# Chunked cross attention: the score matmuls on diagonal quarters of TensorE's array

## What was changed

Each score matmul becomes two. The first takes rows (partitions) 0 to 63 of q's and k's tiles and writes output partitions 0 to 63, the second rows 64 to 127 and output partitions 64 to 127; each names its place in the array, (0, 0) or (64, 64). Both write the same columns of the same bank. The moving columns stay 128, the sums are the same, and the quarters of q's tile that hold zeros are no longer read. All else, the transfers that fill q's tile too, stays as it was.

```diff
                         for g in range(G):
                             dst = s_bank[r % 2][:, (c * G + g) * P:(c * G + g + 1) * P]
                             for k, (a, b) in enumerate(((HI, HI), (HI, LO), (LO, HI))):
-                                ins = nc.tensor.matmul(
-                                    dst, q_sb[v % 2][:, g, a, chunk % 4, :, chunk // 4],
-                                    k_sb[v % 2][:, g, b, :, chunk * CHUNK:(chunk + 1) * CHUNK],
-                                    start=False, stop=k == 2, skip_group_check=True)
+                                for up in range(2):
+                                    rows = slice(64 * up, 64 * up + 64)
+                                    ins = nc.tensor.matmul(
+                                        dst[rows, :], q_sb[v % 2][rows, g, a, chunk % 4, rows, chunk // 4],
+                                        k_sb[v % 2][rows, g, b, :, chunk * CHUNK:(chunk + 1) * CHUNK],
+                                        start=False, stop=k == 2, skip_group_check=True,
+                                        tile_position=(64 * up, 64 * up))
                     ins.then_inc(scored, 1)
```

## The computation

```python
def proj(t, W, b):
    t = t.transpose(0, 2, 1) @ W.T + b
    return t.reshape(N, nc, CHUNK, H, Dh)          # CHUNK 64, H 8, Dh 32
qh, kh, vh = proj(q, Wq, bq), proj(k, Wk, bk), proj(v, Wv, bv)   # q = k = v = ctx
scores = jnp.einsum('bnqhd,bnkhd->bnhqk', qh, kh) * scale
scores = scores + jnp.where(km[:, :, None, None, :] > 0, 0.0, NEG)
attn = jax.nn.softmax(scores, axis=-1)
out = jnp.einsum('bnhqk,bnkhd->bnqhd', attn, vh).reshape(N, T, C)
out = (out @ W_out.T + b_out).transpose(0, 2, 1) * masks + x
mu, var = mean and variance of out over the tokens
return (out - mu) * jax.lax.rsqrt(var + EPS)
```

## The kernel as it stood

| | before |
|---|---|
| time, median of 2 runs | 1304.65 us (1303.45 to 1305.86) |
| time of the profiled execution | 1306.81 us |
| its span | 1305.0 us |
| granted TensorE clock, mean | 0.996 |
| TensorE matmuls, busy | 1266.8 us, 97% of the span, 14360 instructions |
| TensorE weight loads, busy | 1076.0 us, 82%, 14360 instructions |
| VectorE, busy | 1026.5 us, 79% |
| GpSimd, busy | 925.7 us, 71% |
| ScalarE, busy | 874.3 us, 67% |

### Profiler output for the unedited kernel

How to read it: one execution, slowest core, us unless ns; L and a number is a source line. 1 busy time by engine, 2 the same in 40 slices (tenths; PEclk the granted TensorE clock), 3 DMA queues, 4 the chain that set the end, 5 groups by cost and what they waited for, 6 DMA issues and landing times.

```text
span 1305.0 us, 36969 instructions
## 1 busy us (share of the span) xinstructions
PE 1266.8 (97%) x14360; PEld 1076.0 (82%) x14360; DVE 1026.5 (79%) x1901; ACT 874.3 (67%) x1488; POOL 925.7 (71%) x843
## 2 busy tenths in 40 slices
PE   5999999999999999999999999999999999999993
PEld 4788888888888888888888888888888888888872
DVE  4687887887887887887887887887887887887893
ACT  3666676767667576676767667576676767667663
POOL 3577777777777777776777777777777777777764
PEclk9999999999999999999999999999999999999998
DMA  3777787777868778787787868778787777868662
GB/s 105 161 166 155 158 196 156 183 177 155 212 146 209 169 167 190 160 195 160 176 177 161 207 145 208 173 165 188 157 198 161 179 174 164 214 134 210 141 163 81
DMA packets 504078, 221.60 MB, mean 170 GB/s; under 512 B 412768, under 2 KB 446560, under 8 KB 503904
## 3 DMA queue, kind: packets, MB, share of 16 engines
q1 hardware_dynamic: 503904, 219.23, 73.5%
HBM read 84.94 MB, written 33.55 MB: 91 GB/s over the span
## 4 chain that ended last, share of the span: by engine, by line
PE 95%; DVE 1%; ACT 1%; issue 1%; POOL 1%; DMA 0%; ACTq 0%; SPq 0%; POOLq 0%; DVEq 0%
PE qk_bank L705 28%; PE vy_bank L705 14%; PE o_bank L793 14%; PE vy_bank L772 14%; PE s_bank L730 13%; PE t_bank L741 8%; PE s_bank L721 4%; POOL z_sb L468 0%; DMA w_rows<-in_L_xattn_W_in_dram 0%; DVE probs L633 0%; DVE pt_lo L639 0%; ACT w_t L526 0%; PE o_bank L693 0%; ACT k_dense L555 0%; DVE y_sb L624 0%
## 5 line engine op out<-in xcount | busy, mean ns | idle before, releaser
L432 POOL TENSOR_TENSOR probs<-probs,row_inv 128x512 f32<-128x512 f32 x256 | 267.6, 1045 | 80.0 <-DVE row_inv L646 79.8
L543 ACT ACTIVATE probs<-probs 128x512 f32<-128x512 f32 x256 | 163.0, 637 | 161.6 <-DVE probs L633 161.5
L468 POOL TENSOR_TENSOR z_sb<-y_sb,x_sb 128x512 f32<-128x512 f32 x128 | 164.9, 1288 | 135.7 <-DVE y_sb L624 135.7
L458 POOL TENSOR_TENSOR ctx_lo<-ctx_raw,ctx_hi 128x512 fp32r<-128x512 f32 x128 | 162.5, 1291 | 97.7 <-ACT ctx_hi L484 97.7
L793 PEld LDWEIGHTS o_bank<-pt_hi,v_sb 128*128 128x128 f16 x4096 | 186.4, 98 | 46.6 <-issue 33.9
L793 PE MATMUL o_bank<-pt_hi,v_sb 128*128 128x64 f16 x4096 | 216.5, 194 | 5.4 <-DVE pt_lo L639 5.4
L730 PEld LDWEIGHTS s_bank<-k_sb,q_sb 128*128 128x128 f16 x3072 | 193.5, 98 | 30.2
L624 DVE SCALAR_TENSOR_TENSOR y_sb<-vy_bank,y_bias,mask 128x512 f32<-128x512 f32 x128 | 96.1, 751 | 149.5 <-PE vy_bank L705 149.4
L730 PE MATMUL s_bank<-k_sb,q_sb 128*128 128x128 f16 x3072 | 213.3, 219 | 0.0
L793 PE MATMUL o_bank<-pt_lo,v_sb 128*128 128x64 f16 x2048 | 206.2, 193 | 0.0
L639 DVE TENSOR_TENSOR pt_lo<-t_bank,pt_hi 128x512 f16<-128x512 f32 x256 | 175.1, 684 | 23.8 <-ACT pt_hi L569 23.6
(11 more groups left out here) (67 smaller groups left out, 2638.5 us busy)
## 6 DMA issues: line engine op xcount, KB each, us to landing
ctx_raw<-in_ctx_dram SPq DMA_DIRECT2D x64, 512.0 KB, 7.5
k_sb<-k_dense SPq DMA_DIRECT2D x256, 128.0 KB, 2.6
q_sb<-q_dense SPq DMA_DIRECT2D x128, 256.0 KB, 4.7
v_sb<-v_dense SPq DMA_DIRECT2D x512, 64.0 KB, 4.1
x_sb<-in_x_dram SPq DMA_DIRECT2D x64, 512.0 KB, 8.0
mask<-in_mask_Bx1x_ff_dram SPq DMA_DIRECT2D x64, 256.0 KB, 4.0
out_dram<-w_rows SPq DMA_DIRECT2D x32, 512.0 KB, 3.7
out_dram<-w_t SPq DMA_DIRECT2D x32, 512.0 KB, 6.1
```

The source lines that it names most:

```text
L432: pool.tensor_tensor(p3, p3, inv, ALU.mult).then_inc(normed, 1)
L468: pool.tensor_tensor(z_sb[:, v % UB, g, :], y_sb[:, :], x_sb[v % 2][:, g, :], ALU.add) \
L543: nc.scalar.activation(probs[r % 4][:, :], probs[r % 4][:, :], ACT.Exp).then_inc(exp_done, 1)
```

## On the chip

Run time went up by 5.3%.

| | before | after |
|---|---|---|
| time, median of 2 runs | 1304.65 us | 1374.03 us (1373.07 to 1374.98) |
| ratio to before | | 1.0534, 95% interval 1.0505 to 1.0564 |
| span of the profiled execution | 1305.0 us | 1371.3 us |
| granted TensorE clock, mean | 0.996 | 0.996 |
| matmul instructions | 14360 | 17432 |

The kernel became 5.3% slower, by 69.4 us. The forecast was 1390 us, with a range of 1315 to 1495 us.

The account below looks back on a forecast made before the run. The prediction took TensorE to bound the kernel and added 84 us for two layout changes a step to 1305 us, giving 1389 us, forecast as 1390 us. The range was 1315 to 1495 us.

Parts of the forecast that it names:

- a price for each small instruction: Rival theory in the follow-up runs: each small load and matmul costs issue or slower loads, so loss follows their number; no chance given.
- TensorE sets the end, so what the score stage gains or loses shows 256 times.: Whole kernel: TensorE, busy 97% of the span and 95% of the last chain, passes on nearly every nanosecond, 256 times.
- Nothing can be won: if the quarters run side by side, 12 pairs still want 12 x 56 ns.: Score stage: with quarters side by side, 12 pairs still take 0.67 us a step; the zeros cost no time before.
- the case of the forecast in which the quarters don't overlap at all: Score stage: 24 x 56 ns = 1.34 us a step, 172 us more, 1477 us, and with the switches more still.
- The stage grows by at least 0.04 us a step, since small load and matmul pairs can't follow one another faster than the attention stage's 30 ns.: Score stage: 24 small pairs at the attention stage's 30 ns each add at least 0.04 us a step, 10 us in all.
- Each change of layout shows the array's latency, 163 ns, twice a step: 84 us.: Behind the mask's matmul and ahead of the transposes: the array runs empty, about 163 ns each, 0.33 us x 256 = 84 us.
- The switches might hide behind the streams of their neighbours: 1315 us.: Both ends of the score stage: pairs overlap fully, switches hide, only 10 us of issue remain, 1315 us; within 2% had 0.20.

## Review

### Why the prediction was right, and where its terms were off

The forecast was 1390 us, from 1315 to 1495, slower by over 2% with a chance of 0.78. The kernel took 1374.03 us, 5.3% more than 1304.65 us.

**The main cause.** TensorE is busy for 97% of the span, and the change makes it change its array's layout twice a step, from whole to quarters behind the mask's matmul and back to whole ahead of the transposes. At each change no weights are loaded ahead, the next matmul starts 91 to 93 ns later than it did, and the one behind it (on the way in: the pair) is late once more, by some 25 ns on the way in and 52 ns on the way out. With 3 ns within the last pair that is 265 ns a step by the starts of the records, times 256 steps = 68 us, and 69.4 us were measured. Four experiments bear it out. With only one of a step's 12 score matmuls divided, the kernel took 1369.7 us, 94% of the whole loss for a twelfth of the divided work. With six of the 12 whole again it took 1362.4 us (ratio to before 1.0441, interval 1.0419 to 1.0462), where a price for each small instruction would have given 1339 us. With the transposes put between the two halves of the scores, so that the layout changes four times a step with the same instructions, it lost 133.3 us against the same order with whole matmuls (1453.3 against 1320.0 us), 1.9 times the loss for twice the changes. With the columns of the array divided and its rows whole it took 1372.6 us, the same as with quarters.

The wait itself is lost overlap. Without a change of layout whole score matmuls and transposes start 163 to 164 ns ahead of the recorded end of the matmul before. At every change, in all six kernels that have one, the next matmul starts 68 to 70 ns ahead of it (medians), whether the record before is the mask's of 380 ns, a transpose's of 273 ns, a whole score matmul's of 219 ns or a quarter's of 216 or 242 ns.

This wait agrees with the Trainium skill, "TensorEngine Tiling (Array Packing)", Key Properties, which says that changing the tiling mode, and not just the tile, drains the engine. By that rule the trace should show a wait at each change of layout and none between quarters, and it does: 93 ns at a change, and 3 ns from one quarter to the other.

**Point by point.**

- *TensorE sets the end, so what the score stage gains or loses shows 256 times.* Right: the stage and the transposes behind it grew by 0.26 us a step, 67 us in all, and the span by 66.3 us. TensorE's waits for other engines and transfers did not grow: they add up to 22 us, and to 24 us before.
- *Nothing can be won: if the quarters run side by side, 12 pairs still want 12 x 56 ns.* Right: two quarters start 3 ns apart and the pairs 56 ns apart. The moving columns stay 128, and the zeros had cost no time. The overlap is real, and it needs the quarters in turn: with a step's 12 matmuls of one quarter queued ahead of the 12 of the other, matmuls of one quarter started 56 ns behind one another, and the kernel took 1492.7 us. That run comes near the case of the forecast in which the quarters don't overlap at all (1477 us, and more with the changes of layout); some four matmuls of the two sets still ran together in it.
- *The stage grows by at least 0.04 us a step, since small load and matmul pairs can't follow one another faster than the attention stage's 30 ns.* This step failed. The 24 matmuls of a step followed one another at 28 ns on average even with the slower first pair, and 3 ns apart within a pair. So the attention stage's 30 ns is no limit of issue for such pairs; it fits the time of that stage's own 64 moving columns (half of the 56 ns for 128 would be 28 ns), which no run tested by itself. The forecast of 1390 us did not add these 10 us; they only set the lower end of its range, 1315 us.
- *Each change of layout shows the array's latency, 163 ns, twice a step: 84 us.* The mechanism was right and its size was off. The 163 ns were a record's duration (219 ns) less its pitch, the distance from one start to the next (56 ns), as if the next matmul had to wait for the recorded end of the last. It starts some 70 ns ahead of that end: the mask's matmul is recorded until 604.86, and the first quarter starts at 604.79. The wait is 163 - 70 = 93 ns. The forecast in turn had no term for the late start behind it, which is 12 ns where the new work is float16 on the whole array, some 25 ns where it is on quarters and 52 ns where it is float32 transposes. Together a change cost 265 / 2 = 132 ns and not 163, and the sum 68 us and not 84, which is the distance from 1390 to 1374 us. That it is no larger is in part luck: the wait was put 142 ns a step too high, and the missing late starts, with the 3 ns within the last pair, gave 81 ns back.
- *The switches might hide behind the streams of their neighbours: 1315 us.* They did not. Before the change the loads were hidden in that way, with the first score load starting 0.22 us ahead of its matmul. Behind a change of layout the load starts with its matmul, after 0.24 us without any load on the way in and 0.09 us on the way out.

The smaller loads played no visible part. The Trainium skill, "TensorEngine Tiling (Array Packing)", Restrictions, says that column tiling disables the fast weight load. The trace has the load's record at 107 ns for 64 columns where it was 98 ns for 128, and that costs nothing here: after the first pair, pairs started 56 ns apart, as whole matmuls had.

The late start behind a change lies where the second load starts: 27 ns behind the first matmul where the new work is on quarters, 11 ns where it is whole float16 and 55 to 59 ns where it is float32 transposes, against 2 to 7 ns without a change. Its matmul then follows at the usual distance. Why the second load starts that much later, and why the next matmul starts 70 ns ahead of the recorded end, was not taken apart further.

### What to carry to other kernels

By these runs a divided array pays only where it makes fewer slots of moving columns than the whole one. Two halves of a block-diagonal operand take as many columns as the block with its zeros, so there was nothing to gain here, and each stretch of divided work costs its two changes of layout, here 0.22 us a stretch where whole float16 matmuls follow it and 0.26 us where float32 transposes do, and as much for one pair as for twelve. Before dividing an array, count the slots that go away (56 ns each for 128 columns here) against the changes of layout; divided work should stand in one long stretch, and neighbours in the queue should be on different parts of the array.

### What the runs showed of the hardware beyond that

- Two matmuls on halves of the columns that both read all 128 rows ran side by side as fully as two on diagonal quarters: 24 in 0.79 us in both kernels.
- With the two quarters' matmuls queued as 12 and 12, the starts in a step form two trains of 56 ns that overlap by four matmuls. The first train had started nine matmuls when the second began, 6 ns behind, and it ran on to its twelfth. By those starts matmuls of the second quarter began ahead of three that stood before them in the queue. The records do not name the quarter, so this is read from the trains' rhythm and from the tenth record's 243 ns alone.
- Matmuls that stay on one quarter keep the pitch of whole ones, 56 ns for 128 moving columns, though they use a quarter of the array.
